# Input loads packed and reordered, stage pieces read from the inputs, and a weight copy cut into eight parts, in a gated-attention and FFN kernel

## The chip, the cores and the metric

The kernel runs on one core of a Trainium2 chip. The metric is the device time of one execution in microseconds (us). A profiled execution has a span, from its first to its last instruction, and its own device time, which is a little longer.

## The reference

The input x is 4 x 1024 x 256 in float32. One gated linear attention layer with residual and layer norm is followed by a five-matrix FFN with residual and layer norm:

```python
q, k, v = x @ Wq * HK**-0.5, x @ Wk, x @ Wv          # 4 heads of 64 (q, k) and 128 (v)
g = log_sigmoid(x @ gk_w1 @ gk_w2 + gk_b) / 16       # rank 16 between the two
S = exp(g_t)[:, None] * S + k_t[:, None] * v_t[None, :];  o_t = q_t @ S
o = o * rsqrt(mean(o*o) + 1e-5) * rms_w
x = layernorm(x + (o * silu(x @ Wg)) @ Wo)
h = silu(x @ w1.T * w1_s) * (x @ w2.T * w2_s)         # 256 -> 1024
h = gelu(h @ h1.T * h1_s);  h = gelu(h @ h2.T * h2_s) # 1024 -> 1024, twice
x = layernorm(x + h @ w3.T * w3_s)
```

## The kernel before

The sequence is cut into NT = 8 tiles of C = 128 tokens of all four batches. For each tile the attention is computed; its result stays in SBUF (x1). Then the FFN runs over the eight tiles again. Every engine has its own program in a fixed order, and semaphores tie them together.

Matmul operands are split into a rounded high part and a remainder (x_hi and x_lo, wa_hi and wa_lo, wo_hi and wo_lo), three products for each pair. For one tile TensorE computes seven feature groups (0 is gk1, 1 and 2 are gk2, 3 and 4 are q, 5 and 6 are k) and eight token groups (0 to 3 are v, 4 to 7 the gate), through three PSUM banks in turn. ScalarE evacuates each group, and group n waits for the evacuation of group n-3, so a late evacuation on ScalarE stops TensorE. Between the groups stand the scores on the diagonal (L473) and six levels of off-diagonal scores (L461); before a level VectorE multiplies decays into q and k, and behind it it copies the scores out. The feature groups of tile t+1 are computed inside tile t; those of tile 0 form the prelude.

The FFN weights are too large to stay in SBUF during the attention. They are copied into a DRAM tensor, dw, from which they are loaded later: w123r (w1, w2, w3) in tile 0, and wh1r and wh2r (4 MB each) at the end of tile 7, into space that the attention then frees. The FFN needs to know if all weights are exact in the matmul's rounded format. So each tile takes four pieces (704 columns each) of dw into a buffer (stage, two halves), ScalarE rounds them (rounded, L851, in `round_piece`), and VectorE compares (L1178, `look`); from this a flag is made at the end of tile 7, which TensorE reads ahead of the FFN.

All loads and copies are issued by SP, in the order of its program, and SP stops where it waits: for the first copy into dw, for `checked` (a look is done, so half of stage is free), for `x_split` and for `y_out`. The raw attention weights land in the space of v and gate (vg): the evacuation of v for batches 0 to 3 and of the gate for batches 0 to 3 goes over raw weights that have to be split by then.

## Time and profile before

| | |
|---|---|
| median of 3 runs | 1059.03 us (1056.99 to 1063.17) |
| the profiled execution | 1058.53 us, span 1056.4 us |
| mean granted TensorE clock | 0.993 of full speed |
| TensorE busy | 1020.5 us, 97% of the span |
| VectorE busy | 620.0 us, 59% |
| ScalarE busy | 442.0 us, 42% |
| GpSimd busy | 34.3 us, 3% |
| moved by DMA | 50.28 MB |

A share of busy time is an average over the attention, up to about 387 us, and the FFN behind it. It doesn't tell where an engine waits, which the chain and the timelines do.

### The profile page before, as it was taken

Reading aid. Unit: us, or ns where it says so; the run is one execution under the profiler, and the core shown is the slowest. Engines: PE = TensorE matmul, PEld = TensorE weight load, DVE = VectorE, ACT = ScalarE, POOL = GpSimd, SP = SyncE. Lnnn points to the kernel's source line nnn. Section 1 sums busy time; section 2 is a strip of 40 time slices with the busy share of each in tenths; the row PEclk is TensorE's granted clock in tenths of the full one; section 3 lists DMA queues with packets and bytes.
Section 4 is the critical chain, followed back from the end, with each engine's and each line's share of the span. In section 5 each row is a group of like instructions: output and inputs, shape, how many; then the busy total and the mean of one; then the engine's idle time right before and its main releaser. Section 6 shows DMA issues by size and latency. Waiting matters only on the chain.

```text
span 1056.4 us, 23612 instructions
## 1 busy us (share of the span) xinstructions
PE 1020.5 (97%) x9464; PEld 846.7 (80%) x9464; DVE 620.0 (59%) x1187; ACT 442.0 (42%) x722; POOL 34.3 (3%) x66
## 2 busy tenths in 40 slices
PE   7879999999999979999999999999999999999997
PEld 4668787887878768888888888888888888888886
DVE  6567878888788877237337327336436425535534
ACT  3538666576765544125225215224313313423411
POOL 2010100001000000000000000000000000000000
PEclk9899999999999999999999999999999999999999
DMA  7691212112121170000000000000000000000000
GB/s 252 258 307 30 68 47 74 47 47 67 47 74 34 44 317 23 1 1 14 8 1 0 20 0 0 20 0 0 20 0 0 20 0 0 20 0 1 20 1 21
DMA packets 16951, 50.28 MB, mean 48 GB/s; under 512 B 1744, under 2 KB 10384, under 8 KB 16144
## 3 DMA queue, kind: packets, MB, share of 16 engines
q1 hardware_dynamic: 16912, 49.72, 13.7%
q8 instruction: 30, 0.49, 0.2%
q14 instruction: 9, 0.07, 0.0%
HBM read 45.52 MB, written 15.73 MB: 58 GB/s over the span
## 4 chain that ended last, share of the span: by engine, by line
PE 90%; DVE 4%; DMA 3%; issue 1%; ACT 1%; SPq 1%; DVEq 0%; ACTq 0%
PE ps L661 54%; PE ps L407 16%; PE ps L739 5%; PE ps L461 5%; PE ps L523 3%; PE ps L558 2%; DMA stage<-dw 1%; DMA dw<-in_w 1%; PE ps L539 1%; PE ps L486 1%; PE ps L503 1%; PE ps L567 1%; PE ps L473 1%; DVE rounded L1178 0%; PE ps L418 0%
## 5 line engine op out<-in xcount | busy, mean ns | idle before, releaser
L940 ACT ACTIVATE hf<-ps,scales 128x512 f32<-128x512 f32 x128 | 88.3, 690 | 342.0 <-PE ps L661 341.9
L661 PE MATMUL ps<-ha_hi,wh1r 128*128 128x512 f32 x512 | 200.0, 391 | 0.0
L661 PE MATMUL ps<-ha_lo,wh1r 128*128 128x512 f32 x512 | 199.3, 389 | 0.0
L661 PE MATMUL ps<-hb_lo,wh2r 128*128 128x512 f32 x512 | 199.2, 389 | 0.0
L661 PE MATMUL ps<-hb_hi,wh2r 128*128 128x512 f32 x512 | 199.2, 389 | 0.0
L1296 DVE CAST ha_hi<-hf 128x512 fp32r<-128x512 f32 x64 | 27.3, 427 | 158.3 <-ACT hf L940 158.3
L661 PEld LDWEIGHTS ps<-ha_hi,wh1r 128*128 128x128 f32 x512 | 96.1, 188 | 22.7 <-issue 1.9
L661 PEld LDWEIGHTS ps<-hb_hi,wh2r 128*128 128x128 f32 x512 | 96.1, 188 | 20.0
L661 PEld LDWEIGHTS ps<-hb_lo,wh2r 128*128 128x128 f32 x512 | 96.1, 188 | 19.9
L661 PEld LDWEIGHTS ps<-ha_lo,wh1r 128*128 128x128 f32 x512 | 96.1, 188 | 19.5
L1296 DVE CAST hb_hi<-hf 128x512 fp32r<-128x512 f32 x64 | 31.8, 497 | 126.9 <-ACT hf L940 126.9
L661 PE MATMUL ps<-x1t_hi,w123r 128*128 128x512 f32 x256 | 101.5, 396 | 0.8 <-issue 0.7
L661 PE MATMUL ps<-x1t_lo,w123r 128*128 128x512 f32 x256 | 101.2, 395 | 0.0
L1298 DVE TENSOR_TENSOR ha_lo<-hf,ha_hi 128x512 fp32r<-128x512 f32 x128 | 88.1, 688 | 3.3
L1325 DVE SCALAR_TENSOR_TENSOR hf<-ps,scales,sil 128x512 f32<-128x512 f32 x64 | 47.5, 749 | 37.5 <-ACT sil L959 37.4
L461 PEld LDWEIGHTS ps<-q,k 64*64 64x64 f32 x3072 | 50.8, 136 | 18.7 <-issue 18.1
L407 PE MATMUL ps<-wa_hi,x_hi 128*128 128x512 f32 x128 | 55.3, 432 | 8.0 <-ACT vg L763 6.8
L739 PE MATMUL ps<-w123r,ha_hi 128*128 128x256 f32 x256 | 61.7, 284 | 0.3 <-DVE ha_lo L1298 0.3
L739 PE MATMUL ps<-w123r,ha_lo 128*128 128x256 f32 x256 | 61.0, 281 | 0.0
L461 PE MATMUL ps<-q,k 64*64 64x32 f32 x3072 | 55.6, 222 | 5.4 <-issue 3.2
L959 ACT ACTIVATE sil<-ps,scales 128x512 f32<-128x512 f32 x64 | 43.3, 688 | 39.3 <-PE ps L661 38.5
L661 PEld LDWEIGHTS ps<-x1t_hi,w123r 128*128 128x128 f32 x256 | 48.0, 187 | 12.3 <-issue 0.9
(137 smaller groups left out, 1686.6 us busy)
## 6 DMA issues: line engine op xcount, KB each, us to landing
stage<-dw SPq DMA_DIRECT2D x32, 352.0 KB, 3.1
dw<-in_wh SPq DMA_DIRECT2D x2, 4096.0 KB, 29.1
xs<-in_xT SPq DMA_DIRECT2D x8, 512.0 KB, 3.8
xtok<-in_x SPq DMA_DIRECT2D x8, 512.0 KB, 3.8
wh1r<-dw SPq DMA_DIRECT2D x1, 4096.0 KB, 14.4
wh2r<-dw SPq DMA_DIRECT2D x1, 4096.0 KB, 13.2
out<-x SPq DMA_DIRECT2D x7, 512.0 KB, 2.9
dw<-in_w SPq DMA_DIRECT2D x1, 3072.0 KB, 15.1
```

The source lines that it names most:

```text
L407: last = nc.tensor.matmul(dst, a, b, start=i == 0, stop=i == n - 1)
L461: last = nc.tensor.matmul(ps[sub(c), bank_lev[l][par], g * (SUB // 2):(g + 1) * (SUB // 2)], k[head(par), g, sub(c)], right, start=True, s ...
L473: last = nc.tensor.matmul(ps[sub(c), bank_d[par], g * SUB:(g + 1) * SUB], k[head(par), g, sub(c)], q[head(par), g, sub(c)], start=True, st ...
L523: last = nc.tensor.matmul(ps[sub(c), bank, cols], att[sub(c), par, g, :], v[sub(c), b, h * HV:(h + 1) * HV], start=b % 2 == 0 and h < 2, s ...
L558: last = nc.tensor.matmul(ps[head(par), bank_s[c], (b % 2) * 2 * HV + hp * HV:(b % 2) * 2 * HV + (hp + 1) * HV], kt[sub(c), g, head(par)], ...
L661: last = nc.tensor.matmul(dst, as_is(w[:, c, m * P:(m + 1) * P]), as_is(half[:, c, :]), start=c == 0 and half is h_hi, stop=c == n - 1 and ...
L739: mm = nc.tensor.matmul(ps[:, 4 + b % 2, 0:D], as_is(half[:, c, b * C:(b + 1) * C]), as_is(w3r[:, c, :]), start=i == 0, stop=i == 2 * MC - 1)
L940: nc.scalar.activation(hf[:, m % 2, :], ps[:, m % 4, :], ACT.Gelu, scale=scales[:, layer + 1, m:m + 1]).then_inc(gelu_done, 1)
L959: nc.scalar.activation(sil[:, m % 2, :], ps[:, pair_1[m % 3], :], ACT.Silu, scale=scales[:, 0, m:m + 1]).then_inc(sil_done, 1)
L1296: nc.vector.tensor_copy(hi[:, m, :], hf[:, m % 2, :]).then_inc(hi23_ready, 1)
L1298: nc.vector.tensor_tensor(dst[:, m, :], hf[:, m % 2, :], hi[:, m, :].bitcast(F32), ALU.subtract).then_inc(lo_ready, 1)
L1325: nc.vector.scalar_tensor_tensor(hf[:, m % 2, :], ps[:, pair_1[m % 3] + 1, :], scales[:, 1, m:m + 1], sil[:, m % 2, :], ALU.mult, ALU.mult ...
```

## The change

SP's first loads are x^T of tile 0, then one packed load for all that the gates need (gk1 and gk2 with their rows already repeated, the bias, rms_w and the level masks), then the attention weights in three parts and the output weights, and one packed load of constants. The FFN weights come in one tensor, `ffn_w`; the stage pieces are read from it and no longer from dw, so nothing waits for a copy ahead of them. The copy into dw is made in eight parts, one behind each tile's xtok. w123r is loaded in tile 7, ahead of the eighth part, and wh1r is loaded once all eight have landed. In the prelude ScalarE rounds the gate weights and the q and k weights; VectorE splits x first, then the v weights, and the gate weights behind the negated gate of tile 0. The output weights are split in tile 0, behind level 2 (`split_wo`). TensorE and ScalarE wait for the parts of the split at the points where they are first needed.

```diff
 SP:
-            sp.dma_start(raw_gk1, gk1).then_inc(gates_in, 16)
-            for i in range(4):
-                sp.dma_start(gk2_raw[rank_rows(i), :], gk2).then_inc(gates_in, 16)
-            sp.dma_start(gkb_sb[:], gk_b).then_inc(gates_in, 16)
             sp.dma_start(xs[:], xT[0]).then_inc(x_in, 16)
+            sp.dma_start(gpack[:], gate_pack).then_inc(gates_in, 16)
             sp.dma_start(raw_attn[:, :, 0:2 * D], w_attn[:, :, 0:2 * D]).then_inc(wqk_in, 16)
-            sp.dma_start(raw_attn[:, :, 2 * D:], w_attn[:, :, 2 * D:]).then_inc(wrest_in, 16)
-            sp.dma_start(raw_o, w_o).then_inc(wrest_in, 16)
...
-            sp.dma_start(dw[:, 0:N123], w123).then_inc(w123_copied, 16)
-            sp.wait_ge(w123_copied, 16)
+            sp.dma_start(raw_attn[:, :, 2 * D:4 * D], w_attn[:, :, 2 * D:4 * D]).then_inc(wv_in, 16)
+            sp.dma_start(raw_attn[:, :, 4 * D:], w_attn[:, :, 4 * D:]).then_inc(wg_in, 16)
+            sp.dma_start(raw_o, w_o).then_inc(wo_in, 16)
+            sp.dma_start(cst[:], const_pack).then_inc(consts_in, 16)
...
                 sp.dma_start(stage[:, i % 2, :],
-                             dw[:, bass.ds(t * LOOKS * CW + i * CW, CW)]).then_inc(stage_in[i % 2], 16)
+                             ffn_w[:, bass.ds(t * CT + i * CW, CW)]).then_inc(stage_in[i % 2], 16)
...
                 sp.dma_start(xtok[:], x[:, bass.ds(t * C, C), :].rearrange("b p d -> p b d")).then_inc(xtok_in, 16)
+                if not more_x:
+                    sp.wait_ge(w_copied, 3 * 16)
+                    sp.dma_start(w123r[:].bitcast(F32), dw[:, 0:N123]).then_inc(w123_in, 16)
+                sp.dma_start(dw[:, bass.ds(t * CT, CT)], ffn_w[:, bass.ds(t * CT, CT)]).then_inc(w_copied, 16)
 
             tile_loads(0, first=True)
-            sp.dma_start(w123r[:].bitcast(F32), dw[:, 0:N123]).then_inc(w123_in, 16)
-            sp.dma_start(dw[:, N123:N123 + NH], wh1).then_inc(wh_copied, 16)
-            sp.dma_start(dw[:, N123 + NH:], wh2).then_inc(wh_copied, 16)
             tile_loads(1)
-            sp.wait_ge(wh_copied, 32)
             with sp.Fori(2, NT - 1) as t:
                 tile_loads(t)
             tile_loads(NT - 1, more_x=False)
+            sp.wait_ge(w_copied, NT * 16)
 ScalarE, prelude and first tile:
+                if first and b == 2:
+                    act.wait_ge(w_split, 4)
                 evacuate(g_vg(t, 4 + b), 11 + b, gate[:, b, :], ACT.Silu)
...
+            act.wait_ge(gates_in, 16)
+            act.wait_ge(zeroed, 1)
+            nc.scalar.activation(gk1_a[:], gk1_raw, ACT.Copy).then_inc(gk1_split, 1)
+            nc.scalar.activation(gk2_s[:], gk2_raw, ACT.Copy).then_inc(gk1_split, 1)
+            nc.scalar.activation(gk1_b[:, :, 0:96], gk1_raw[:, :, 0:96], ACT.Copy).then_inc(gk1_split, 1)
+            act.wait_ge(wqk_in, 16)
+            nc.scalar.activation(wa_hi[:, :, 0:2 * D], raw_attn[:, :, 0:2 * D], ACT.Copy).then_inc(w_hi, 1)
 VectorE:
+            def split_wo():
+                dve.wait_ge(wo_in, 16)
+                nc.vector.tensor_scalar(wo_hi[:], raw_o, rms, None, ALU.mult).then_inc(w_hi, 1)
+                dve.wait_ge(w_hi, 4)
+                nc.vector.scalar_tensor_tensor(wo_lo[:], raw_o, rms, wo_hi[:].bitcast(F32), ALU.mult,
+                                               ALU.subtract).then_inc(w_split, 1)
...
                 level(t, 2)
-                if not first:
+                if first:
+                    split_wo()
+                else:
                     lo_o(t - 1, 0)
...
+            def split_part(arrived, cols, n):
+                dve.wait_ge(arrived, 16)
+                nc.vector.tensor_copy(wa_hi[:, :, cols], raw_attn[:, :, cols]).then_inc(w_hi, 1)
+                dve.wait_ge(w_hi, n)
+                nc.vector.tensor_tensor(wa_lo[:, :, cols], raw_attn[:, :, cols], wa_hi[:, :, cols].bitcast(F32),
+                                        ALU.subtract).then_inc(w_split, 1)
+
+            split_part(wv_in, slice(2 * D, 4 * D), 2)
             neg_gate(0)
+            split_part(wg_in, slice(4 * D, 6 * D), 3)
```

On SP, the first rows of the program. Before, up to the stage pieces of tile 0 (xs is x^T, vg the raw attention and output weights):

```order
1 L335 DMA y<-in_gk 128x32
2 L337 DMA og<-in_gk 16x256 x4
3 L338 DMA gkb_sb<-in_gk_b 128x2
4 L339 DMA xs<-in_xT 128x1024
5 L340 DMA vg<-in_w_attn 128x2x512
6 L341 DMA vg<-in_w_attn 128x2x1024
7 L342 DMA vg<-in_w_o 128x1024
8 L343 DMA cst<-in_consts 128x192
12 L347 DMA scales<-in_s_in 128x32
13 L348 DMA dw<-in_w 128x6144
14 L355 DMA stage<-dw 128x704 x2
```

After, from the same point up to the first part of the copy:

```order
1 L342 DMA xs<-in_xT 128x1024
2 L343 DMA gpack<-in_gate_pack 128x707
3 L344 DMA vg<-in_w_attn 128x2x512
4 L345 DMA vg<-in_w_attn 128x2x512
5 L346 DMA vg<-in_w_attn 128x2x512
6 L347 DMA vg<-in_w_o 128x1024
7 L348 DMA cst<-in_const_pack 128x480
8 L354 DMA stage<-in_ffn_w 128x704 x2
9 L363 DMA xs<-in_xT 128x1024
10 L354 DMA stage<-in_ffn_w 128x704 x2
11 L368 DMA xtok<-in_x 128x4x256
12 L372 DMA dw<-in_ffn_w 128x2816
```

x^T moved from the seventh load to the first, and the 3 MB copy ahead of the stage pieces is gone. SP's rows of tile 7 and the handover to the FFN, after the change:

```order
38 L354 DMA stage<-in_ffn_w 128x704 x4
39 L368 DMA xtok<-in_x 128x4x256
40 L371 DMA w123r<-dw 128x6144
41 L372 DMA dw<-in_ffn_w 128x2816
42 L382 DMA wh1r<-dw 128x8192
43 L385 DMA wh2r<-dw 128x8192
```

Before, wh1r followed xtok directly; w123r and a part of the copy have come between. On VectorE, the prelude from the split of x to q2 of tile 0, before:

```order
6 L990 CAST x_hi<-xs 128x1024
7 L992 TENSOR_TENSOR x_lo<-xs,x_hi 128x1024
8 L1264 CAST wa_hi<-vg 128x2x512
9 L1266 TENSOR_TENSOR wa_lo<-vg,wa_hi 128x2x512
10 L1112 TENSOR_TENSOR rank<-ps,rank 16x512
11 L1270 CAST wa_hi<-vg 128x2x1024
12 L1272 TENSOR_SCALAR wo_hi<-vg,rms 128x1024
13 L1274 TENSOR_TENSOR wa_lo<-vg,wa_hi 128x2x1024
14 L1276 SCALAR_TENSOR_TENSOR wo_lo<-vg,rms,wo_hi 128x1024
15 L1118 SCALAR_TENSOR_TENSOR ex<-gl,ex 128x1024
16 L1006 TENSOR_TENSOR q<-q,decay 128x2x256 x2
```

And after, the same stretch:

```order
1 L1002 CAST x_hi<-xs 128x1024
2 L1004 TENSOR_TENSOR x_lo<-xs,x_hi 128x1024
3 L1272 TENSOR_TENSOR gk_a<-gpack,gk_a 128x2x16
4 L1274 TENSOR_TENSOR gk_s<-gpack,gk_s 16x256
5 L1124 TENSOR_TENSOR rank<-ps,rank 16x512
6 L1278 TENSOR_TENSOR wa_lo<-vg,wa_hi 128x2x512
7 L1283 CAST wa_hi<-vg 128x2x512
8 L1285 TENSOR_TENSOR wa_lo<-vg,wa_hi 128x2x512
9 L1130 SCALAR_TENSOR_TENSOR ex<-gl,ex 128x1024
10 L1283 CAST wa_hi<-vg 128x2x512
11 L1285 TENSOR_TENSOR wa_lo<-vg,wa_hi 128x2x512
12 L1018 TENSOR_TENSOR q<-q,decay 128x2x256 x2
```

The two operations on the output weights (wo_hi, wo_lo) have left the prelude, the negated gate (ex from gl) stands between the two last parts of the split, and the cast of the q and k weights has gone to ScalarE.

## Rows read from the trace of the kernel before

**Rows 1.** Chain that ended last, in order of time: start us, us, what

```profile
8.59 15.08 DMA dw<-in_w
23.69 3.51 DMA stage<-dw
...
34.08 2.94 PE ps L407 x12
...
65.67 11.70 DMA stage<-dw
...
121.00 1.16 PE ps L473 x64
...
165.80 1.16 PE ps L473 x64
```

**Rows 2.** Timeline of TensorE: start us, us, instruction, [idle before it <-releaser]

```profile
1.31 6.41 PE L636 MATMUL ps<-kt 128*128 128x512 f32 x8 [1.31 <-POOL kt L1372]
...
9.28 0.47 PE L418 MATMUL ps<-x_hi,gk_a 128*128 128x512 f32 x1 [1.56 <-DVE x_lo L992]
...
17.54 0.50 PE L407 MATMUL ps<-x_hi,wa_hi 128*128 128x512 f32 x1 [0.81 <-ACT q L763]
...
23.61 1.16 PE L473 MATMUL ps<-q,k 64*64 64x64 f32 x64
...
28.55 0.50 PE L407 MATMUL ps<-wa_hi,x_hi 128*128 128x512 f32 x1 [1.28 <-ACT vg L763]
...
69.35 1.16 PE L473 MATMUL ps<-q,k 64*64 64x64 f32 x64
...
78.81 0.79 PE L407 MATMUL ps<-wa_hi,x_hi 128*128 128x512 f32 x1 [5.54 <-ACT vg L763]
```

**Rows 3.** Timeline of SP's DMA issues, prelude and end of tile 7

```profile
3.49 0.43 SPq L339 DMA_DIRECT2D xs<-in_xT  x1
...
374.65 0.44 SPq L382 DMA_DIRECT2D wh1r<-dw  x1
```

**Rows 4.** Timeline of VectorE, prelude and tile 0

```profile
7.18 0.69 DVE L990 CAST x_hi<-xs 128x1024 fp32r<-128x1024 f32 x1
...
11.17 0.68 DVE L1112 TENSOR_TENSOR rank<-ps,rank 16x512 fp32r<-16x512 f32 x1 [0.18 <-ACT rank L763]
...
14.98 0.76 DVE L1272 TENSOR_SCALAR wo_hi<-vg,rms 128x1024 fp32r<-128x1024 f32 x1 [0.60 <-DMA scales<-in_s_in]
...
17.98 1.28 DVE L1276 SCALAR_TENSOR_TENSOR wo_lo<-vg,rms,wo_hi 128x1024 fp32r<-128x1024 f32 x1
...
38.15 0.69 DVE L1017 TENSOR_TENSOR q<-q,tot 128x512 f32<-128x512 f32 x1 [0.94 <-PE ps L461]
...
41.39 1.23 DVE L998 TENSOR_TENSOR x_lo<-xs,x_hi 128x1024 fp32r<-128x1024 f32 x1 [1.34 <-ACT x_hi L802]
```

**Rows 5.** Timeline of ScalarE, prelude

```profile
16.91 1.07 ACT L763 ACTIVATE q<-ps 128x512 f32<-128x512 f32 x2
20.43 1.06 ACT L797 ACTIVATE decay<-ex 128x1024 f32<-128x1024 f32 x1 [2.45 <-DVE ex L1118]
```

**Rows 6.** DMA issues by line: size of one, median us from issue to landing

```profile
dw<-in_wh SPq DMA_DIRECT2D x2, 4096.0 KB, 29.1
xs<-in_xT SPq DMA_DIRECT2D x8, 512.0 KB, 3.8
...
wh1r<-dw SPq DMA_DIRECT2D x1, 4096.0 KB, 14.4
...
w123r<-dw SPq DMA_DIRECT2D x1, 3072.0 KB, 12.3
```

**Rows 7.** Stretches: length, busy us of each engine, granted clock (PEclk), DMA share, GB/s

```profile
35.00:55.00 20.00, 16.41 (x265) 12.72 (x265) 9.86 (x17) 12.09 (x16) 0.00 (x0) 0.74 0.90 343
...
42.00:44.00 2.00, 1.19 (x4) 0.67 (x4) 2.00 (x4) 0.10 (x1) 0.00 (x0) 1.00 1.14 477
```

**Rows 8.** Timeline of TensorE, first matmuls on w123r and on wh1r

```profile
387.34 0.47 PE L661 MATMUL ps<-x1t_hi,w123r 128*128 128x512 f32 x1 [0.73 <-issue]
...
412.44 0.40 PE L661 MATMUL ps<-ha_hi,wh1r 128*128 128x512 f32 x1
```

More of the change, by code:

```diff
@@ L66 @@
 CW = (N123 + 2 * NH) // NCHECK
+CT = LOOKS * CW
+NCST = P + SUB
+NMASK = LEVELS * (SUB // 2)
+GPACK = KC * P + D + HP + 1 + NMASK
+CPACK = NCST + D + 4 * MC
 def level_masks():
@@ L78, in level_masks, with build @@
     return m
-def build(nc, x, xT, w_attn, w_o, gk1, gk2, gk_b, rms_w, w123, wh1, wh2, s_in, w3_s, consts, level_mask, out):
+def build(nc, x, xT, w_attn, w_o, gate_pack, ffn_w, const_pack, out):
     ctx = ExitStack()
@@ L581, in tile @@
                 level(t, 1, first)
+                if first:
+                    pe.wait_ge(w_split, 3)
                 token_group(t, 4)
@@ L647, in _ @@
             tile(0, first=True)
+            pe.wait_ge(w_split, 4)
             with pe.Fori(1, NT - 1) as t:
@@ L813, in hi_o, with v_out, gate_out @@
                                      ACT.Copy).then_inc(ogt_hi_out, 1)
-            def v_out(t, b):
+            def v_out(t, b, first=False):
+                if first and b == 2:
+                    act.wait_ge(w_split, 3)
                 evacuate(g_vg(t, b), 7 + b, v[:, b, :], ACT.Copy)
-            def gate_out(t, b):
+            def gate_out(t, b, first=False):
+                if first and b == 2:
+                    act.wait_ge(w_split, 4)
                 evacuate(g_vg(t, 4 + b), 11 + b, gate[:, b, :], ACT.Silu)
@@ L866, in tile @@
                     normed_heads(t - 1, 0)
-                v_out(t, 2)
+                v_out(t, 2, first)
                 if not first:
@@ L877, in tile @@
                 gate_out(t, 1)
-                gate_out(t, 2)
+                gate_out(t, 2, first)
                 round_piece(t, 2)
@@ L1186, in tile @@
                 level(t, 2)
-                if not first:
+                if first:
+                    split_wo()
+                else:
                     lo_o(t - 1, 0)
@@ L1437 @@
     flat = lambda w: w.reshape(P, -1)
-    consts = np.zeros((P, P + SUB), np.float32)
+    consts = np.zeros((P, CPACK), np.float32)
     consts[:, :P] = np.eye(P, dtype=np.float32)
-    consts[:, P:] = np.tile(np.eye(SUB, dtype=np.float32), (NSUB, 1))
+    consts[:, P:NCST] = np.tile(np.eye(SUB, dtype=np.float32), (NSUB, 1))
+    consts[:, NCST:NCST + D] = a["L0_ffn_w3_s"][None, :]
+    consts[:, NCST + D:] = flat(np.stack([a[f"L0_ffn_{n}_s"].reshape(MC, P).T for n in ("w1", "w2", "h1", "h2")], axis=1))
+    gates = np.zeros((P, GPACK), np.float32)
+    for i in range(4):
+        for c in range(KC):
+            gates[:, c * P + 32 * i:c * P + 32 * i + LR] = a["L0_attn_gk_w1"][c * P:(c + 1) * P]
+        gates[32 * i:32 * i + LR, KC * P:KC * P + D] = a["L0_attn_gk_w2"]
+    gates[:, KC * P + D:KC * P + D + HP] = a["L0_attn_gk_b"].reshape(HP, P).T
+    gates[:, KC * P + D + HP] = a["L0_attn_rms_w"]
+    gates[:, GPACK - NMASK:] = flat(level_masks())
     sent = {
@@ L1445 @@
         "w_o": rows(a["L0_attn_Wo"], H),
-        "gk1": rows(a["L0_attn_gk_w1"], KC),
-        "gk2": a["L0_attn_gk_w2"],
-        "gk_b": a["L0_attn_gk_b"].reshape(HP, P).T,
-        "rms_w": a["L0_attn_rms_w"],
-        "w123": np.concatenate([flat(rows(a["L0_ffn_w1_w"].T, KC)), flat(rows(a["L0_ffn_w2_w"].T, KC)),
-                                flat(rows(a["L0_ffn_w3_w"].T, MC))], axis=1),
-        "wh1": flat(rows(a["L0_ffn_h1_w"].T, MC)),
-        "wh2": flat(rows(a["L0_ffn_h2_w"].T, MC)),
-        "s_in": np.stack([a[f"L0_ffn_{n}_s"].reshape(MC, P).T for n in ("w1", "w2", "h1", "h2")], axis=1),
-        "w3_s": a["L0_ffn_w3_s"],
-        "consts": consts,
-        "level_mask": level_masks(),
+        "gate_pack": gates,
+        "ffn_w": np.concatenate([flat(rows(a["L0_ffn_w1_w"].T, KC)), flat(rows(a["L0_ffn_w2_w"].T, KC)),
+                                 flat(rows(a["L0_ffn_w3_w"].T, MC)), flat(rows(a["L0_ffn_h1_w"].T, MC)),
+                                 flat(rows(a["L0_ffn_h2_w"].T, MC))], axis=1),
+        "const_pack": consts,
     }
```

72 lines of the change are left out of this document (23 added, 49 removed).

## The prediction

> **What bounds the kernel now.** I began with the chain that ended last: TensorE holds it nearly everywhere, so only its waits and its slow stretches are to be had. In order of time, that chain shows two stretches that are not TensorE's [rows 1]. The 3 MB copy in memory holds it from 8.59 for 15.08 us, and the first stage piece for 3.51 us more. At 65.67 the next stage piece holds it for 11.70 us. The same view gives the length of a tile in which nothing is wrong: from 121.00 to 165.80, 44.80 us.
>
> Next I read TensorE's own timeline [rows 2]. The scores on the diagonal open a tile: at 23.61 in tile 0, at 69.35 in tile 1, and tile 2 begins at 121.00. Tile 1 thus takes 51.65 us, 6.85 more than a steady one. Its stall stands at 78.81: 5.54 us idle behind an evacuation by ScalarE, and then a matmul of 0.79 us where the same one took 0.50 us at 28.55. In the prelude TensorE ends its warm-up at 1.31 + 6.41 = 7.72, starts on gk1 at 9.28, on the last feature group at 17.54, and stalls 1.28 us at 28.55 for the first evacuation of v, which stands on ScalarE behind the rounding of stage piece 0.
>
> Then the queue, VectorE and ScalarE, to see what those points wait for. x^T is issued by SP only at 3.49, after six small gate loads [rows 3]; VectorE starts to split it at 7.18 [rows 4]. On VectorE the output weights are split at 14.98 and 17.98, ahead of the negated gate, and ScalarE's decays idle 2.45 us for that gate at 20.43 [rows 5].
>
> **The change, part by part.** All points are counted in the time of the kernel before.
>
> *x first, packed gates.* x^T goes out at about 0.73, where the first load stood, 2.76 us earlier. A 512 KB load lands in a median of 3.8 us [rows 6], so it is there near 4.5; from the cast to the first gk1 matmul took 9.28 - 7.18 = 2.10 us [rows 2, 4], so TensorE could start at 6.6. Two subtractions for gk1 and gk2 now stand behind the split of x on VectorE: about 0.6 us, making 7.2. The warm-up frees TensorE at 7.72. I take 7.75: 1.53 us gained. From below: 362 KB of gates and 512 KB of q and k weights land behind x, and ScalarE has to round them (three small copies, and one 128x1024 at about the 1.06 us of the decays [rows 5]) before rank. If the bulk comes 1 us later than I think, about 1 us of this is lost; nothing can be gained beyond the warm-up.
>
> *To q.* From gk1 to the evacuation of q0 at 16.91 the chain is rank, its low part, gl and three softplus steps, with no load in it. The one thing now put in is the low half of the q and k weights, behind the low part of rank. That part ran at 11.17 for 0.68 [rows 4]; it now ends at 10.3, the subtraction of 128x1024 takes 1.23 us (as at 41.39 [rows 4]) and is done at 11.55. Three feature groups of six matmuls follow, at 2.94 us for twelve [rows 1] plus one wait about 4.1 us, so 15.65. q0, 1.53 us early, is out at 15.95, so it stays the later of the two: the last feature group starts at 16.0 instead of 17.54. The extra wait costs nothing.
>
> *v before the gate weights, output weights last.* v's weights are split by 13.4, so token group 0 follows the feature group directly at 17.6. VectorE now meets the negated gate when softplus is done, near 15.5, not at 19.18; decay is at 16.75 instead of 20.43, so k's two evacuations are over at 18.9, before either token group needs a bank. Token groups 0 and 1 run through in 2.94 us, and the diagonal starts at 20.6 instead of 23.61: 3.0 us gained. VectorE then splits the last third (0.69 + 1.23) by 18.5 and starts q2 by about 20.6, a microsecond before level 0 asks for it.
>
> *Stage pieces from the inputs.* They are issued by 5.4, with 3.8 MB ahead of and in them; at the pace of wh1r (4 MB in 14.4 us [rows 6]) they land by about 15, not at 27.2. The 1.28 us idle at 28.55, goes, and with it a little more, since groups 2 and 3 now run without a break as twelve matmuls: about 1.5 us. Level 1 then starts 4.5 us early. I bound this from 3.0 (only the diagonal's gain) to 5.5.
>
> *Split of the output weights inside tile 0.* 0.76 + 1.28 = 2.04 us [rows 4] are put in behind level 2 on VectorE. Queued behind them are look 1, level 3 and the x split, and the third gate evacuation on ScalarE now waits for them, with x_hi behind it. VectorE idles 0.94 us at 38.15 and 1.34 us at 41.39, together 2.28, just over 2.04. ScalarE's detour is worth about 0.3 us on x_hi, which is what the next tile's first matmul waits for. I take a loss of 0.3; nothing at best, the whole 2.0 if the cover is gone.
>
> *Copies in eight parts.* The 8 MB that kept the queue full until after 65.67 are gone from there. A part of 1.4 MB is issued right behind each xtok, and the next stage piece follows more than ten microseconds later, so tile 1 should take 44.8: 6.85 us gained. The clock's fall behind that stall is in this figure already.
>
> *Handover to the FFN.* w123r, loaded long before in the kernel before, now goes out behind tile 7's xtok, where wh1r went out at 374.65 [rows 3]. It took 12.3 us in tile 0, also behind an xtok and with a 4 MB copy behind it [rows 6]: it lands at 387.0. The first matmul that reads it starts at 387.34, after 0.73 us of reading the flag and branching [rows 8], which now can begin at 387.0: 0.35 us lost, between nothing and 4 us (below). The eighth copy lands near 392, and only then wh1r goes out: 14.4 us more is 406.4, needed at 412.44 [rows 8]. wh2r goes out at once behind it, and is wanted some thirty microseconds later. Both hidden.
>
> **The sum.** -4.5 + 0.3 - 6.85 + 0.35 = -10.7 us. The profiled execution took 1058.53 us (its span 1056.4 and 2.1 us around it), half a microsecond under the median of the runs, 1059.03. So the span should be 1045.7 and the time 1047.8.
>
> **The rivals.**
>
> *The handover waits for the copy too.* If w123r and the eighth copy share the DMA engines instead of following each other, w123r lands up to 1.4 MB later, at 14.4 us for 4 MB some 5 us. Against it: the stage piece at 65.67 took 11.70 us behind copies issued 25 us earlier and none of them let it past [rows 1], and w123r's own 12.3 us were measured with a copy behind it. It would give 1052.5. Chance 12%.
>
> *The clock falls otherwise.* Between 35 and 55 the granted clock averaged 0.74 of 2.4 GHz [rows 7]: 10.4 of the 20 us at 1.2 GHz, after a stretch in which TensorE was busy 1.19 of 2 us. With the engine 82% busy, those cost at most 10.4 / 2 * 0.82 = 4.3 us. I keep this fall, since the same waits stand ahead of it. If the shorter prelude keeps the clock up, 1044 (8%). If the later level 3 and 4 bring the fall forward, up to 4 us more, 1051.5 (8%). The Trainium skill ("TensorE: Matmul & The Clock Gate", HAM oscillation — how this bites in real kernels) has the engine throttled by its own waits and released by activity; by it a wait that split_wo lengthens is a candidate, and by it the fall at 78.81 goes with the stall. The trace agrees for the two falls that it has.
>
> *The early loads come slower.* With bulk right behind x, gates and q/k weights could land 3 us later than assumed, and the prelude would give 1.5 instead of 4.5: 1051. Chance 6%.
>
> *Slower than before: wh1r late.* It now waits for the last copy. In the old time it must be issued by 412.44 - 14.4 = 398.0; every microsecond later is one lost. The gain is eaten if the copy lands at 409, and the kernel is slower by 0.5% if it lands at 414, 27 us behind w123r, for 1.4 MB. Two copies of 4 MB landed in a median of 29.1 us with 3 MB ahead of them [rows 6]. It would give 1065. Chance 3%.
>
> **How the numbers follow.** The likeliest case has 62%, 1047.8, alone 1045.5 to 1050. Of the rest, 8% lie at 1044, 26% around 1051 to 1052.5, 3% above 1064 and 1% at no change. The range 1044.0 to 1052.0 leaves out about 2 in 10. A measurement of this kernel tells a change from none at about 0.5%, 5.3 us: faster means below 1053.7. Faster 0.89, same 0.07 (the tails of the middle cases), slower 0.04.
>
> **What would show it.** gk1 at about 7.75; the last feature group at 16.0; the diagonal of tile 0 at 20.6, of tile 1 near 65.1, of tile 2 near 109.9 with no idle for a stage piece between; from there tiles of 44.8. w_hi 4 and w_split 4 done before the gates of group 2 are wanted. w123r landing within half a microsecond of the end of tile 7's last product; wh1r landed at least 5 us before its first matmul. The prediction is wrong if tile 1 still shows a wait on the stage, if the first FFN matmul idles more than 1 us on w123r, or if the steady tiles, each now with a copy beside it, are longer than 44.8: a tenth of a microsecond in each would already cost 0.6 us.

## The result, and the profile after

The changed kernel takes a median of 1042.53 us (1041.54 to 1048.93, 4 runs), beside 1058.11 us (1056.99 to 1063.17) for the kernel before: a ratio of 0.9849 [0.9819, 0.9879]. It is faster, and by 15.6 us rather than 10.7. The forecast was 1047.8 with a range from 1044.0, so the time lies below the range. Two later measurements of the same kernel gave medians of 1044.72 and 1045.80 us, with ratios of 0.9863 [0.9841, 0.9884] and 0.9869 [0.9842, 0.9896]. These two lie just inside the range, so the gain beyond the forecast is some 3 to 5 us and not sharply known.

The page of the profiled execution (1043.34 us): its span, and the busy time of each engine with its share.

```profile
span 1041.4 us, 23618 instructions
...
PE 1017.2 (98%) x9464; PEld 845.8 (81%) x9464; DVE 618.7 (59%) x1182; ACT 444.1 (43%) x726; POOL 34.1 (3%) x64
```

TensorE's timeline after the change, at the points that answer to [rows 2] and [rows 8], and some between:

```profile
6.90 0.50 PE L418 MATMUL ps<-x_hi,gk_a 128*128 128x512 f32 x1
...
10.21 0.73 PE L424 MATMUL ps<-rank,gk_s 128*128 128x512 f32 x2 [2.10 <-DVE rank L1124]
...
11.47 0.56 PE L407 MATMUL ps<-x_hi,wa_hi 128*128 128x512 f32 x1 [0.52 <-DVE wa_lo L1278]
...
12.25 0.63 PE L407 MATMUL ps<-x_hi,wa_lo 128*128 128x512 f32 x1
...
17.30 0.39 PE L407 MATMUL ps<-x_hi,wa_hi 128*128 128x512 f32 x1
...
21.48 1.16 PE L473 MATMUL ps<-q,k 64*64 64x64 f32 x64
...
37.45 1.14 PE L461 MATMUL ps<-q,k 64*64 64x32 f32 x64 [1.48 <-DVE att L1055]
...
38.97 0.71 PE L418 MATMUL ps<-x_hi,gk_a 128*128 128x512 f32 x1 [0.38 <-DVE x_lo L1010]
...
44.91 1.09 PE L503 MATMUL ps<-cst,k 128*128 128x128 f32 x8 [1.51 <-DVE att L1055]
...
62.86 1.16 PE L473 MATMUL ps<-q,k 64*64 64x64 f32 x64
...
372.77 0.48 PE L663 MATMUL ps<-x1t_hi,w123r 128*128 128x512 f32 x1 [2.86 <-issue]
...
397.69 0.39 PE L663 MATMUL ps<-ha_hi,wh1r 128*128 128x512 f32 x1
```

Counted from one point to the next, the profiled executions of the two kernels differ so (us):

| stretch | before | after | difference | means of 3 and 4 profiles | forecast |
|---|---|---|---|---|---|
| start to the diagonal of tile 0 | 23.61 | 21.48 | -2.13 | -3.6 | -3.0 |
| tile 0 | 45.74 | 41.38 | -4.36 | -4.7 | -1.5 + 0.3 |
| tile 1 | 51.65 | 44.47 | -7.18 | -6.9 | -6.85 |
| tiles 2 to 6 | | | +0.15 | +0.1 | 0 |
| tile 7, to the first FFN matmul | 42.61 | 41.56 | -1.05 | +1.3 | +0.35 |
| the rest of the FFN | 669.06 | 668.63 | -0.4 | -0.5 | 0 |
| span | 1056.4 | 1041.4 | -15.0 | -14.4 | -10.7 |

The fifth column is over all profiles of the two kernels that were taken (before, before_a, before_b against after, after_again, after_b, after_c; below). The clearest row is tile 1. No idle stands at its groups any more, and the chain passes from TensorE to TensorE until the diagonal of tile 2 at 107.33, where [rows 1] has it at 121.00 in the kernel before. The line that is off is tile 0, by 3.5 us in the means. Its waits on the scores are still there, and yet it is shorter. The first FFN matmul idles 2.86 us instead of 0.73. The forecast had nothing for the 0.5 us in the FFN. That stretch takes 669.1 to 669.2 us in every profile with the kernel before and its weight tensors, and 668.5 to 668.9 in the others (669.88 in `fill_tile0`, see below); what makes the difference was not tried.

The waits in tile 0 have changed place, though. These are the rows of the kernel before that answer to 37.45, 38.97 and 44.91:

```profile
40.20 1.14 PE L461 MATMUL ps<-q,k 64*64 64x32 f32 x64 [0.52 <-DVE att L1043]
...
42.67 0.50 PE L418 MATMUL ps<-x_hi,gk_a 128*128 128x512 f32 x1 [1.34 <-DVE x_lo L998]
...
48.67 1.97 PE L503 MATMUL ps<-cst,k 128*128 128x128 f32 x8 [1.01 <-DVE att L1043]
```

With the split of the output weights in tile 0, level 4 waits 1.48 us instead of 0.52, and gk1 of tile 1 waits 0.38 instead of 1.34. The two together are 1.86 us in both kernels.

The clock in tile 0 comes next. The stretches below give the length, the busy time of each engine, the granted clock, the DMA share and GB/s; they answer to [rows 7].

```profile
12.00:14.00 2.00, 2.00 (x7) 1.52 (x6) 1.25 (x2) 1.94 (x3) 0.00 (x0) 0.50 0.99 395
38.00:40.00 2.00, 1.62 (x44) 1.32 (x38) 2.00 (x3) 0.79 (x1) 0.00 (x0) 0.77 1.24 321
40.00:42.00 2.00, 2.00 (x46) 1.35 (x45) 1.12 (x3) 0.98 (x2) 0.00 (x0) 0.50 0.76 310
42.00:44.00 2.00, 1.40 (x34) 0.92 (x30) 1.50 (x3) 1.70 (x3) 0.00 (x0) 0.88 0.80 338
```

The clock fell to 1.2 GHz within 38 to 40 and was back within 42 to 44: 3.4 us at the low level, against 10.2 to 10.4 in the profile before. The transposes of k at 44.91 took 1.09 us; at the low clock of the kernel before they took 1.97. From level 1 to the first gk1 of tile 1 the two kernels keep a constant distance of 3.7 us (30.14 to 26.42, and 42.67 to 38.97), and 3.8 us still at the transposes; then it widens to 6.5 us at the diagonal of tile 1, while the kernel before runs on at half clock. The clock also fell in the prelude this time, in the first line of the view: nine feature matmuls follow each other at 0.43 us instead of 0.23, which put the last group at 17.30 instead of the 16.0 of the forecast. In `after_again`, without that fall, it starts at 15.88.

The queue, at the end of tile 7, and what its transfers took (KB of one, median us to landing); they answer to [rows 3] and [rows 6]:

```profile
359.38 0.38 SPq L368 DMA_DIRECT2D xtok<-in_x  x1
359.81 0.51 SPq L371 DMA_DIRECT2D w123r<-dw  x1
360.36 0.55 SPq L372 DMA_DIRECT2D dw<-in_ffn_w  x1
...
375.00 0.33 SPq L382 DMA_DIRECT2D wh1r<-dw  x1
```

```profile
dw<-in_ffn_w SPq DMA_DIRECT2D x8, 1408.0 KB, 7.1
...
w123r<-dw SPq DMA_DIRECT2D x1, 3072.0 KB, 11.7
...
wh1r<-dw SPq DMA_DIRECT2D x1, 4096.0 KB, 12.3
```

w123r left at 359.81 and was there 11.7 us later, at 371.5, with the copy behind it; the first matmul on it starts 1.24 us after that. Nothing shows that it shared the engines with the copy: in `w123_early`, with no copy behind it and no xtok ahead, the same load takes 9.7 us, and 512 KB of xtok ahead at that pace are 1.6 us more (an estimate). wh1r, issued at 375.0, landed at 387.3, 10 us before 397.69.

VectorE and ScalarE, around the output weights' split in tile 0:

```profile
37.69 1.23 DVE L1010 TENSOR_TENSOR x_lo<-xs,x_hi 128x1024 fp32r<-128x1024 f32 x1 [0.38 <-ACT x_hi L804]
```

```profile
34.69 0.60 ACT L765 ACTIVATE vg<-ps 128x512 f32<-128x512 f32 x1 [2.12 <-DVE wo_lo L1197]
```

The third gate evacuation waits 2.12 us for wo_lo, as expected, and VectorE's idle ahead of x_lo shrinks from 1.34 us [rows 4] to 0.38. The cover was there: the 2.04 us lengthened TensorE's wait at level 4 and shortened the one at gk1 by the same 0.96 us, so gk1 of tile 1 kept its 3.7 us.

### The profile page after: what moved, and what is told of

Same layout as the page of the kernel before. It is cut to its first block, busy times and chain, and to the rows that moved or that the text cites. A ratio compares the mean times of both kernels' runs of the same rounds, so it can differ in the third digit from the quotient of the medians.

```text
span 1041.4 us, 23618 instructions
## 1 busy us (share of the span) xinstructions
PE 1017.2 (98%) x9464; PEld 845.8 (81%) x9464; DVE 618.7 (59%) x1182; ACT 444.1 (43%) x726; POOL 34.1 (3%) x64
## 4 chain that ended last, share of the span: by engine, by line
PE 91%; issue 3%; DVE 3%; DMA 2%; ACT 0%; SPq 0%; POOL 0%; DVEq 0%; POOLq 0%; ACTq 0%
PE ps L663 56%; PE ps L407 16%; PE ps L741 5%; PE ps L461 4%; PE ps L523 2%; PE ps L558 1%; PE ps L539 1%; DMA w123r<-dw 1%; PE ps L486 1%; PE ps L473 1%; PE ps L503 1%; DMA vg<-in_w_attn 1%; PE ps L567 1%; PE ps L418 1%; DVE x L1106 0%
## 5 line engine op out<-in xcount | busy, mean ns | idle before, releaser
L952 ACT ACTIVATE hf<-ps,cst 128x512 f32<-128x512 f32 x128 | 88.3, 690 | 342.1 <-PE ps L663 342.0
L1337 DVE SCALAR_TENSOR_TENSOR hf<-ps,cst,sil 128x512 f32<-128x512 f32 x64 | 47.5, 750 | 40.1 <-ACT sil L971 39.4
L971 ACT ACTIVATE sil<-ps,cst 128x512 f32<-128x512 f32 x64 | 43.4, 687 | 40.9 <-PE ps L663 40.7
L663 PEld LDWEIGHTS ps<-x1t_hi,w123r 128*128 128x128 f32 x256 | 48.6, 190 | 14.4 <-issue 3.1
L663 PEld LDWEIGHTS ps<-x1t_lo,w123r 128*128 128x128 f32 x256 | 48.6, 190 | 11.3
## 6 DMA issues: line engine op xcount, KB each, us to landing
wh1r<-dw SPq DMA_DIRECT2D x1, 4096.0 KB, 12.3
w123r<-dw SPq DMA_DIRECT2D x1, 3072.0 KB, 11.7
```

Of the source, the lines that this page charges most:

```text
L663: last = nc.tensor.matmul(dst, as_is(w[:, c, m * P:(m + 1) * P]), as_is(half[:, c, :]), start=c == 0 and half is h_hi, stop=c == n - 1 and ...
L952: nc.scalar.activation(hf[:, m % 2, :], ps[:, m % 4, :], ACT.Gelu, scale=scales[:, layer + 1, m:m + 1]).then_inc(gelu_done, 1)
L971: nc.scalar.activation(sil[:, m % 2, :], ps[:, pair_1[m % 3], :], ACT.Silu, scale=scales[:, 0, m:m + 1]).then_inc(sil_done, 1)
L1337: nc.vector.scalar_tensor_tensor(hf[:, m % 2, :], ps[:, pair_1[m % 3] + 1, :], scales[:, 1, m:m + 1], sil[:, m % 2, :], ALU.mult, ALU.mult ...
```

## The experiments

Five questions stood open: what each half of the change is worth alone, what the clock has to do with tile 0, what the handover costs, whether the output weights belong in tile 0, and how much one kernel's profile differs from execution to execution. Each run is named by its label, with its ratio to the kernel before on the same chip.

**The halves.** `copies_only` keeps the prelude of before and takes the copies of after. `prelude_only` is the reverse:

```diff
 prelude_only, against the changed kernel:
+            sp.dma_start(dw[:, 0:N123], ffn_w[:, 0:N123]).then_inc(w_copied, 16)
+            sp.wait_ge(w_copied, 16)
...
-                             ffn_w[:, bass.ds(t * CT + i * CW, CW)]).then_inc(stage_in[i % 2], 16)
+                             dw[:, bass.ds(t * CT + i * CW, CW)]).then_inc(stage_in[i % 2], 16)
...
             tile_loads(0, first=True)
+            sp.dma_start(w123r[:].bitcast(F32), dw[:, 0:N123]).then_inc(w123_in, 16)
+            sp.dma_start(dw[:, N123:N123 + NH], ffn_w[:, N123:N123 + NH]).then_inc(w_copied, 16)
+            sp.dma_start(dw[:, N123 + NH:], ffn_w[:, N123 + NH:]).then_inc(w_copied, 16)
```

> The kernel before, with only the stage pieces read from the inputs, the copy in eight parts and w123r loaded in tile 7. Theory (each part acts by itself): tile 1 loses its stage stall (7.2 us), tile 0 its 1.3 to 1.5 us stall at the first evacuation of v, and the handover costs about 2.1 us more than before: span near 1049.8 with the clock's fall in tile 0 as long as before (some 10 us at half clock), 1047 if the shorter fall of the changed kernel came from the copies. Rival (the prelude decides how long the fall is): the fall stays at 10 us here. A third thing is told apart too: the two gaps of 1.1 and 1.9 us inside tile 7 that the kernel before shows without a releaser; if bulk traffic ahead of or under them makes them, they go or stay with it.

> The changed kernel with the copies of the kernel before (3 MB ahead of the first stage piece, 8 MB at the end of tile 0, w123r in tile 0, stage pieces from dw). Theory: the diagonal of tile 0 starts about 2 us earlier than before (21.5), the stage stall of tile 0 nearly goes since the queue also starts 3 us earlier, the stall in tile 1 stays at 5 to 7 us: span 1052 to 1054. If the prelude and not the copies shortened the clock's fall in tile 0, it is near 5 us here, and the span is 1051 or less; otherwise it stays near 10 us.

`copies_only`: 1050.11 us, 0.9901 [0.9883, 0.992]. `prelude_only`: 1059.70 us, 0.9991 [0.9975, 1.0006]. So 10.5 us come from the copies alone, none from the prelude alone, and about 15 from both together. The prelude did become shorter there: the diagonal of tile 0 stands at 19.92. TensorE's timeline in `prelude_only` says where that went:

```profile
63.70 1.16 PE L474 MATMUL ps<-q,k 64*64 64x64 f32 x64
...
77.35 0.80 PE L408 MATMUL ps<-wa_hi,x_hi 128*128 128x512 f32 x1 [9.73 <-ACT vg L766]
```

Tile 1 opens 5.65 us earlier than in the kernel before and waits 9.73 us instead of 5.54 for the stage piece behind 8 MB of copies. That piece is due when the queue is empty, whatever TensorE does. By 77.35 TensorE is only 1.46 us ahead of 78.81 [rows 2], and at the end of the kernel nothing is left. The expected span of 1052 to 1054 us was thus missed, with 1055.4.

**The same kernel again.**

> The changed kernel once more, unaltered, for the spread of its clock: times of 1041.5 to 1049 were seen, with clocks of 0.997 to 0.990. Theory: the spread comes with the granted clock alone, so the time falls by about 1 us for each 0.001 of clock (0.1% of a span of 1040), and in the profile the falls stand at the waits of the prelude, of tile 0 and of the handover. Rival: the falls stand at the same places and have the same length in each execution.

1044.72 us, 0.9863 [0.9841, 0.9884]. Its diagonal of tile 0 stands at 20.20, and the clock did not fall in its prelude; the fall in tile 0 is again 3.4 us long; the wait on w123r is 3.47 us. Over the sixteen runs of the changed kernel the time rises by about 0.8 us for each 0.001 that the mean clock falls (1041.54 us at 0.997, 1048.93 at 0.990), near the 1 us of the theory; what lowers the clock isn't shown by this.

**Idle filled with matmuls.** One matmul of zeros in float32, into a bank that is free and with 1.02 us of busy time, is put behind the last token group and behind the third group of the next tile, both in tile 0, where TensorE waits for the scores:

```diff
 fill_tile0, against the changed kernel:
                 token_group(t, 7)
+                if first:
+                    nc.tensor.matmul(ps[:, bank_o[1], :], kt[:, 0, :], kt[:, 0:B, :].rearrange("p b c -> p (b c)"),
+                                     start=True, stop=True)
...
                     nxt(2)
+                if first:
+                    nc.tensor.matmul(ps[:, bank_o[1], :], kt[:, 0, :], kt[:, 0:B, :].rearrange("p b c -> p (b c)"),
+                                     start=True, stop=True)
```

`fill_prelude` has one such matmul between the feature groups 0 and 1 of the prelude instead; `before_filled` has the two in tile 0 of the kernel before.

> The changed kernel with two matmuls more in tile 0 on zeros, into a bank that is not yet used: one behind token group 7, where TensorE waits 1.48 us for level 3, and one behind gk2, where it waits 1.51 us. Theory (the waits of tile 0 bring the clock down there): the fall of 3 to 10 us at half clock in tile 0 is gone, tile 0 takes 41 us or less in each profile, and the median falls by 2 to 4 us against the changed kernel, with a smaller spread. Rival (the fall has another cause): tile 0 keeps a fall, and the median is the same or 0.5 us longer from the added work.

> The changed kernel with one matmul more on zeros between gk1 and gk2, where TensorE idles 1.8 to 2.1 us. Theory: the fall at 11 to 15 us, seen in some profiles, is gone, and the diagonal of tile 0 starts at 20.2 in each; worth 1 us or less in the median. Rival: the added matmul (1.4 to 1.6 us) delays gk2 and the prelude loses 0.3 us.

> The kernel before with the same two matmuls on zeros in tile 0. Theory (prediction's 4.3 us bound on the fall of 10.4 us in tile 0): tile 0 gets 2.5 to 4 us shorter, and all of it is lost again in tile 1, where the stage piece behind 8 MB of copies arrives when it arrives: the wait at 78.8 grows from 5.5 to 8 or 9 us, and the time is the same, 1058 to 1061. Rival: the wait in tile 1 keeps its length and the time falls by 3 us.

`fill_tile0`: 1043.53 us, 0.9854 [0.9824, 0.9884]. `fill_prelude`: 1046.05 us, 0.9884 [0.9853, 0.9915], no gain. `before_filled`: 1058.73 us, 0.9999 [0.998, 1.0018]. In `fill_tile0` the clock stays up through tile 0, which takes 40.62 us, but the prelude of that profile has a fall and its diagonal is at 22.86; there gk2 also waits 3.28 us for rank instead of 2.10. The 2 to 4 us expected from `fill_tile0` did not come: its ratio is that of the changed kernel within the intervals. In `before_filled` 3.4 us at the low clock are left, and the stall on the stage piece takes all that it gained, as in `prelude_only`:

```profile
67.87 1.22 PE L473 MATMUL ps<-q,k 64*64 64x64 f32 x64
...
80.16 0.80 PE L407 MATMUL ps<-wa_hi,x_hi 128*128 128x512 f32 x1 [8.20 <-ACT vg L769]
```

**w123r earlier.** It is loaded behind the loads of tile 2, with the first three parts of the copy, instead of in tile 7. `w123_early_filled` adds the three fills.

```diff
 w123_early, against the changed kernel:
-                if not more_x:
-                    sp.wait_ge(w_copied, 3 * 16)
-                    sp.dma_start(w123r[:].bitcast(F32), dw[:, 0:N123]).then_inc(w123_in, 16)
...
             tile_loads(1)
-            with sp.Fori(2, NT - 1) as t:
+            tile_loads(2)
+            sp.wait_ge(w_copied, 3 * 16)
+            sp.dma_start(w123r[:].bitcast(F32), dw[:, 0:N123]).then_inc(w123_in, 16)
+            with sp.Fori(3, NT - 1) as t:
```

> The changed kernel with w123r loaded behind tile 2, when three parts of the copy have landed, in place of tile 7. Theory: the first FFN matmul waits 2.86 us on w123r in the changed kernel and 0.73 of it is the flag, so 2.1 us are gained: span 1039.3, and the fall of the clock behind that wait goes too (another 0.5 to 1). Rival (the wait is code or flag, not w123r): no gain. Second rival: 3 MB beside tile 3 delay its stage pieces and cost what is gained.

> The changed kernel with w123r loaded behind tile 2 and with all three matmuls on zeros. Theory: the gains add, no fall of the clock before the FFN, 2 us from w123r and 2 to 4 us from the clock: median 1039 to 1041. Rival: the falls move elsewhere and the median stays near 1043.

`w123_early`: 1043.45 us, 0.9839 [0.9819, 0.9859], 1.3 us under the changed kernel on the same chip, with intervals that overlap; its profile has 10.2 us at the low clock in tile 0 and a span of 1042.2 us, where 1039.3 was expected. `w123_early_filled`: 1041.98 us, 0.9842 [0.9812, 0.9871], above the 1039 to 1041 expected. The first FFN matmul of `w123_early`, on TensorE's timeline:

```profile
373.37 0.47 PE L663 MATMUL ps<-x1t_hi,w123r 128*128 128x512 f32 x1 [0.73 <-DVE x1t_lo L1176]
```

The wait is 0.73 us, as in the kernel before, and tile 7 takes 40.53 us to this point.

**The output weights in the prelude.** `split_wo()` is called behind the last `split_part` and no longer in tile 0.

> The changed kernel with the split of the output weights in the prelude again, behind that of the gate weights and ahead of q2, and not in tile 0. Theory (2.04 us of VectorE are covered in tile 0 and are not in the prelude): q2 starts 2 us later, level 0 waits for it, the diagonal starts as early as before (20.2) and level 1 comes 1 us later; the third gate evacuation no longer waits 2.1 us. The time is 0 to 1.5 us longer than the changed kernel's. Rival (the place doesn't matter): the same, and level 4's wait of 1.48 us gets shorter by what level 0 loses.

1048.51 us, 0.9893 [0.9868, 0.9918]. The changed kernel had one run on this chip (1042.68 us); against its three ratios 2.5 to 4.7 us are lost, where 0 to 1.5 were expected. VectorE's timeline shows more than the 2.04 us of the two instructions:

```profile
18.36 1.53 DVE L1195 TENSOR_SCALAR wo_hi<-vg,gpack 128x1024 fp32r<-128x1024 f32 x1
...
19.93 1.52 DVE L1197 SCALAR_TENSOR_TENSOR wo_lo<-vg,gpack,wo_hi 128x1024 fp32r<-128x1024 f32 x1
21.37 1.58 DVE L1018 TENSOR_TENSOR q<-q,decay 128x512 f32<-128x512 f32 x2
```

GpSimd works beside it, and TensorE waits for q2:

```profile
17.83 1.51 POOL L1397 TENSOR_TENSOR tot<-decay 128x512 f32<-128x512 f32 x1 [14.54 <-ACT decay L799]
```

```profile
20.15 1.16 PE L473 MATMUL ps<-q,k 64*64 64x64 f32 x64
...
23.09 1.14 PE L461 MATMUL ps<-q,k 64*64 64x32 f32 x64 [1.78 <-DVE q L1018]
```

The diagonal is on time at 20.15, but level 0 then waits 1.78 us for q2, which stands behind the split. Beside GpSimd's instruction at 17.83 wo_hi takes 1.53 us; in tile 0 of the changed kernel it takes 0.73. wo_lo, beside GpSimd's later and smaller instructions, takes 1.52 instead of 1.28. This wait of 1.78 us is all that the edit is shown to cost. The rest of the loss isn't assigned: the profile also has two falls in tile 0, and tile 7 takes 45.61 us, 3.0 more than the changed kernel's mean, with idles and a fall at places that the edit doesn't touch.

**More profiles of both.** For the size of the falls there are two more profiles of the kernel before and one of the kernel after, and then a run of after, one of the copies alone, and one of the copies alone with the two fills, all three on one chip.

> The kernel before, unaltered, for one more profile. Theory 1 (the length of the fall of the clock in tile 0 is drawn anew in each execution, in both kernels): about 3.4 or about 10.3 us at half clock, without regard to the kernel. Theory 2 (the late prelude makes it long): 10 us or more here, as in the two profiles with the old prelude so far. The start of tile 2 stays near 121 to 123 in either case, since the stage piece behind the copies sets it.

> The kernel before, unaltered, another profile; the same two theories as for the one ahead of it.

> The changed kernel, unaltered, a third profile. Theory 1: tile 0 has 3.4 or 10.3 us at half clock. Theory 2: 3.4, or none. The gap without a releaser of 1 to 1.8 us in level 0 of tile 7, absent in its first profile alone, is there again if it belongs to the program and not to the change. First FFN matmul: a wait of 2.9 to 3.5 us.

> The kernel with only the copies changed, with the two matmuls on zeros in tile 0. Theory (the prelude is worth more than forecast since with it the fall of the clock in tile 0 is shorter, 3.4 instead of 10.3 us at half clock): with the fall filled away the old prelude gains 3 to 4 us here, against copies alone, and stands only 3 us behind the changed kernel: a ratio of 0.987 to 0.988. Rival (the prelude is worth 5 us by its own steps): 1 us gained or less, the distance stays 5 us.

> Copies alone once more, on the same chip as the other three of this call: a ratio near 0.990, and 10 us or more at half clock in tile 0 if the late prelude makes the fall long.

> The changed kernel on the same chip: a ratio of 0.985 to 0.986, and by theory 3.4 us at half clock in tile 0.

One run each: before_a 1060.62 us, before_b 1056.81, after_b 1042.68. `copies_filled`: 1047.05 us, 0.9889 [0.9863, 0.9916]. `copies_only_b`: 1049.79 us, 0.9908 [0.9881, 0.9935]. `after_c`: 1045.80 us, 0.9869 [0.9842, 0.9896]. The stretch of tile 0 in which the clock falls, first in `copies_only_b`, then in `copies_filled`:

```profile
36.00:52.00 16.00, 11.92 (x230) 9.19 (x226) 7.64 (x11) 10.39 (x14) 0.00 (x0) 0.81 0.43 148
```

```profile
36.00:52.00 16.00, 13.57 (x279) 10.24 (x272) 9.25 (x16) 11.11 (x15) 0.00 (x0) 1.00 0.43 149
```

Filled, TensorE stays at full clock with the old prelude too, and tile 0 falls from 43.40 to 40.70 us. That is 2.7 us, and the medians differ by as much (1049.79 to 1047.05), though the intervals of the two ratios overlap.

`after_c` showed that the new prelude does not always have the short fall. In the same ten microseconds the granted clock was 0.55 there, and 0.83 in `after_b`:

```profile
36.00:46.00 10.00, 8.60 (x141) 6.67 (x134) 5.71 (x8) 5.17 (x8) 0.00 (x0) 0.55 0.58 208
```

```profile
36.00:46.00 10.00, 7.62 (x148) 5.96 (x148) 5.94 (x9) 5.82 (x9) 0.00 (x0) 0.83 0.64 227
```

**Both remedies.** `w123_early` with the two fills in tile 0.

> The changed kernel with w123r behind tile 2 and the two matmuls on zeros in tile 0, without the one in the prelude. Theory: 2 us from w123r and 1 to 2 us from the clock on top of the changed kernel; a ratio of 0.982 to 0.984. Rival: the fall in the prelude or in tile 7 takes it back, and it is within 1 us of the changed kernel.

1041.12 us, 0.983 [0.9804, 0.9856], the fastest of all and 4.7 us under the changed kernel on the same chip; its slowest run (1043.32) is below the fastest of `after_c` (1043.86). Its mean clock, and the first FFN matmul:

```profile
core 0: 1038.5 us, clock 0.999
```

```profile
369.63 0.47 PE L669 MATMUL ps<-x1t_hi,w123r 128*128 128x512 f32 x1 [0.72 <-DVE x1t_lo L1182]
```

Over all profiles (us; the low clock of a tile is worked out from stretches of 2 us; in `before_a` and `wo_in_prelude` two falls stand in tile 0):

| kernel | to the diagonal of tile 0 | tile 0 | of it at 1.2 GHz | tile 1 | tile 7 to the first FFN matmul |
|---|---|---|---|---|---|
| before | 23.61 | 45.74 | 10.2 | 51.65 | 42.61 |
| before_a | 24.58 | 49.13 | 6.8 + 10.2 | 51.04 | 40.85 |
| before_b | 24.03 | 45.56 | 10.2 | 51.59 | 40.62 |
| before_filled | 23.75 | 44.12 | 3.4 | 54.50 | 41.70 |
| copies_only | 24.17 | 44.20 | 10.2 | 44.43 | 45.20 |
| copies_only_b | 23.91 | 43.40 | 6.8 | 44.46 | 43.47 |
| copies_filled | 23.89 | 40.70 | 0 | 44.49 | 43.14 |
| prelude_only | 19.92 | 43.78 | 3.4 | 56.45 | 42.70 |
| after | 21.48 | 41.38 | 3.4 | 44.47 | 41.56 |
| after_again | 20.20 | 42.19 | 3.4 | 44.49 | 43.36 |
| after_b | 20.36 | 41.44 | 3.4 | 44.55 | 41.87 |
| after_c | 19.76 | 43.40 | 10.2 | 44.48 | 43.73 |
| w123_early | 21.19 | 43.35 | 10.2 | 44.50 | 40.53 |
| fill_prelude | 20.20 | 43.41 | 6.8 | 44.50 | 43.37 |
| fill_tile0 | 22.86 | 40.62 | 0 | 44.50 | 43.51 |
| w123_early_filled | 19.98 | 40.65 | 0 | 44.55 | 42.64 |
| w123_early_fill_t0 | 19.89 | 40.65 | 0 | 44.47 | 40.75 |
| wo_in_prelude | 20.15 | 44.99 | 3.4 + 3.4 | 44.49 | 45.61 |

## Why the prediction was right in kind and too small in size

**Tile 1's stall: right.** -6.9 us in the means against -6.85, and 44.43 to 44.55 us for tile 1 in each kernel with the new copies, however it was changed otherwise. `copies_only` has this term and the stage stall of tile 0, and it is most of the change.

**The prelude: right in size, wrong at points of the way.** Forecast -3.0 us at the diagonal. The eleven profiles with the new prelude average 20.5, the seven with the old one 24.0: -3.5 us. gk1 came at 6.90 and not at 7.75, since the warm-up was shorter than in the profile that I read, but that gained nothing: gk2 waits 2.10 us for rank. ScalarE evacuates rank behind its rounding of the q and k weights, and these arrive only at 7.90:

```profile
7.90 1.06 ACT L929 ACTIVATE wa_hi<-vg 128x1024 fp32r<-128x1024 f32 x1 [1.70 <-DMA vg<-in_w_attn]
```

In `after_b`, where gk1 starts 0.6 us later, gk2 starts only 0.2 us later, at 10.42. In `fill_tile0` the same weights come at 9.28 and gk2 at 11.59: that is the rival of the slow early loads, in one profile and for 1.4 us. The forecast's 4.1 us for three feature groups was also short, since 18 matmuls at 2.94 us for twelve are 4.4, and `after_again` took 4.36 (11.52 to 15.88). Last, in the first profile a fall of the clock cost the prelude over a microsecond.

**The pieces for tile 0, and split_wo: right.** The wait for the stage piece is gone from tile 0; split_wo cost nothing up to gk1 of tile 1, forecast 0.3. In the prelude it makes level 0 wait 1.78 us.

**"I keep this fall, since the same waits stand ahead of it": the step that failed.** The waits are not the same (0.52 and 1.34 us became 1.48 and 0.38), and to price the fall as the same 10.4 us was wrong: its length isn't fixed by them, since executions of one kernel with equal waits have 3.4 and 10.2 us. Tile 0 has 12.5 us at the low clock in the mean of the three profiles of before, and 5.1 in the mean of the four of after. `copies_only_b` and `copies_filled` give a price: 2.7 us for 6.8 us at the low clock, 0.4 for each, as the forecast had it (10.4 us for at most 4.3). The other profiles with the new copies, each held against the 40.65 us without a fall (`wo_in_prelude` left out), give 0.2 to 0.45 and 0.32 over all (`after_c`: 2.75 us for 10.2). The 7.4 us between the two means are thus worth 2.4 to 3.0 of the 3.5 us that tile 0 gained beyond the forecast; the rest isn't assigned. With no fall tile 0 takes 40.6 to 40.7 us with either prelude. Nearest was the rival in which the shorter prelude keeps the clock up (8%), though only in part. That it is the prelude is not shown: with the new prelude and nothing filled in tile 0 seven profiles have 3.4 to 10.2 us (four of them 3.4; wo_in_prelude left out), with the old one five have 6.8 to 17, and these overlap. The moved waits are a second candidate. `wo_in_prelude` has the new prelude with the old waits (0.52 and 1.34) and one fall of 3.4 us behind them, which speaks against it, in one profile. The rival in which the later levels bring the fall forward came half true: in three of the four profiles of the changed kernel the fall starts behind the wait at level 4 (from 36 or 38 on), where before it started behind the one at gk1 (from 44 on), but it is no longer than 10.2 us in any. What decides the length of a fall in one execution stays open.

**"The sum is made against 1058.53 us": right for the first measurement, up to 2.5 us low for the later ones.** The first had 1058.11 us for the kernel before. The three profiled executions of before have a mean span of 1056.5, so some 1058.6 us, but the medians of its later runs are 1058.5 to 1061.0, with single ones up to 1066. For the copies alone the forecast's terms give 8.0 us (1.5 + 6.85 - 0.35) and the spans of the profiles 7.6 (1056.5 to a mean of 1048.9), while the medians say 10.6 to 10.9. The difference lies in runs without a trace, and I can't say where in them. The fall's spread in tile 0, 6.8 us more in `before_a` alone, is of that kind.

**The handover: mis-sized, though it was named.** Forecast +0.35 us, measured +1.3 in the means. The wait is 1.8 to 3.5 us instead of 0.73, more than the 1 us that the prediction named as a sign of being wrong. There are two causes. The first matmul starts 1.24 us after the landing, where the forecast had 0.73. And the forecast took from one profile that TensorE's attention ends 11.96 us after the load behind xtok is issued (374.65 to 386.61), which nearly covers 12.3 us. In that profile TensorE has an idle stretch with no releaser just there:

```profile
385.95 0.65 PE L539 MATMUL ps<-state,q 64*64 64x128 f32 x12 [1.93 <-issue]
```

`before_a` and `before_b` lack it, and there it is 9.9 us. In the four profiles of the changed kernel it is 10.0 to 11.5 us, against 11.7 to 12.2 for the load. With w123r early tile 7 takes 40.53 and 40.75 us, 2 us less than the mean of 42.6 of the changed kernel; `w123_early_filled`, with 42.64, has the short wait too (0.87) and doesn't show that gain. It has a fall of 3.4 us at 332 to 338 in tile 7, as `copies_only`, `prelude_only` and `wo_in_prelude` have one at 338 to 352; in these four, SP issues xtok of tile 7 31.3 to 31.7 us after the diagonal, and in the others 28.2 to 30.0 us after it, so the fall goes with some 2 us. The rest of the scatter are two idle stretches of TensorE with no releaser in tile 7: one of 1.05 to 1.75 us, in all profiles but `after` and `after_b`, and the one just shown, of 1.93 us in `before`, of 1.4 to 1.5 in two of after, in `fill_prelude` and in `wo_in_prelude`, and of 0.9 in `before_filled`. The first stands there with the old copies and with the new, so they don't make it; what the two are was not tried.

**A fall behind the handover, not foreseen, and free where it is short.** In all ten profiles that load w123r in tile 7 the clock falls for 3.4 us (6.8 in `fill_tile0`) behind that wait, and in none of the other eight. In `after`:

```profile
374.00:376.00 2.00, 2.00 (x6) 1.57 (x5) 1.29 (x2) 1.55 (x3) 0.00 (x0) 0.50 0.34 96
```

Yet the FFN takes 668.5 to 668.8 us from there to the end with the fall of 3.4 us, and 668.6 to 668.9 in the kernels with an early w123r. The fall of 6.8 us in `fill_tile0` is not free: 669.88. With an early w123r the chain through the first FFN tile is VectorE's, as in `w123_early_fill_t0`:

```profile
377.20 0.60 DVE ha_lo L1316
377.80 0.06 DVE og L1083
377.86 0.46 issue
378.32 0.68 DVE ogt_lo L1321
379.00 0.66 DVE hf L1343
379.66 0.61 DVE ha_lo L1316
```

So the slow matmuls of a short fall are, it seems, made up for in waits that TensorE has there anyway; this is read from the chain and was not tested.

**wh1r late, and the copy shared with w123r: neither.** 10 us of slack, and 11.7 us for w123r with the copy behind it.

**The parts do not add.** My sum took prelude and copies as independent terms, which they are in one direction only. The prelude is worth 4.0 and 5.4 us once the copies are cut (1049.79 to 1045.80 and 1050.11 to 1044.72, each pair on one chip), and nothing without that (0.9991). In the sum the prelude's part is 3.0 of the -4.5; it has this condition, and the prediction did not say so.
